# The summing stage of a graph kernel: a ring of eight groups, messages on VectorE, other one-hot shares

## The chip, the cores and the metric

The kernel runs on one core of a Trainium2 chip. The metric is the device time of one execution in microseconds; lower is better. Before the change it is 21456.69 us, the median of three runs (21441.4 to 21559.49).

## The reference

The program is one step of a graph network on 50000 nodes with 16 channels and 850000 edges (two of 400000 random edges each way, and one loop for each node). It layer-normalizes the nodes, runs a first small layer with a weight matrix for each edge type, and then a second layer, which is nearly all of the work:

```
w   = relu(edge_attr @ w1 + b1) @ w2 + b2          # per edge: 256 + 64 weights
msg = [ x[dst] . wa (16 channels),  (x[dst] . wb) outer sh1 (4 x 3 channels) ]
out = segment_mean(msg, src)                        # 28 channels per node
s, v = batch_norm(out)
node1 = segment_mean( (s[dst] . wa' + (v[dst] . sh1) . wb') * c, src )
return x + batch_norm(node1)
```

The change is in how `out` is summed: each edge's message of 28 channels and a constant one (29 numbers) is added to the row of its node.

## The kernel before, in words

The edges are cut into 832 groups of 1024. A first pass over all groups (`edges()`) computes the 16 scalar channels and the 4 gates of every message and scatters them as rows of 74 numbers to `rows_d` in device memory. The place of a row is chosen so that each stretch of 512 rows (a half) holds edges of nodes of one bin only; a bin is 512 nodes, and there are 98. Of some 1700 halves the first 512 are summed beside the last groups of this pass. The others are summed after it in a stage of their own, `sums()`, which is the stage that the change touches. The last pass, `back()`, reads all rows again for the second convolution.

In `sums()` a group is two halves, thus 1024 rows, laid out as 128 partitions by 8 tiles. There are 600 groups, four to a turn of the loop. No planner orders the work: each engine runs its own written-out order and waits on counting semaphores.

- SyncE (`feed_sum`, L667 to L682) waits until the matrix products of the group four before are done (L675, `R.summed`), and then issues two DMAs (L677), one for each half. For each half it first loads the half's number from the table `bin_sb` into a register and turns it into an address (`listed_row`, L643 and L644).
- GpSimd (L835 to L890) builds, for each group in this order, the 4 x 3 vector channels from gates and directions (`vectors`, L844), the two additions of finished sums to `node_sum` (`add`, L869, one for each half of the group three before), and then the second and third parts of the values (`rest`, L851, and `last`, L856). A value is split into three bf16 numbers whose sum is the f32 value: the upper 16 bits of the value, the upper 16 bits of what is left, and again. Each addition loads the half's bin from `bin_sb` into a register first.
- VectorE (L1907 to L1940) builds, for six or five of the eight tiles by turns (`SUM_DVE = (6, 5)`), a one-hot of 512 columns that marks each row's node (`hot_nodes`, L1918), and then sums the three parts of the group two before out of PSUM (`join`, L1925).
- ScalarE (L1377 to L1400) builds the other two or three one-hots, as a square (L1386) and one rectifier over all of them (L1391).
- TensorE (L1103 to L1124) multiplies one-hots by parts, 32 products of 128 x 128 by 87 columns (L1118), into one of four PSUM pairs.

The rows of a group stay in `srow`, a ring of four places, in which the three parts of a value have a tile of rows each. One-hots and PSUM pairs have four places too.

Of the kernel before, what the change touches and what calls it, by code (L numbers as in the profile page):

```python
# [36 lines left out]
P = 128  # L37
# [18 lines left out]
SUM_DVE = (6, 5)  # L56
# [10 lines left out]
def build(nc, N, NG, x, src_cols, dst_cols, typ_cols, vec_cols, dst_row, attr, attr_rows, turn_no,  # L67
# [23 lines left out]
    ETURNS = EARLY // (2 * GPT)  # L91
    assert EARLY % (2 * EPT) == 0 and 2 * EPT * (EBODY - 1) - NB >= EARLY and EARLY <= 32 * 16
    assert K % 4 == 0 and NB <= HB and 5 * NB <= 512 and HCAP <= 16 * P and (HCAP + 1) * HALF <= FAR

# [18 lines left out]
    with ExitStack() as ctx:  # L113
# [252 lines left out]
        v = carve([NB * 4 * SW, GPT * 3 * TPG * ROW])  # L366
        at = 0
        for n in (GPT * TPG * 4 * P // 2, (TPG - min(SUM_DVE)) * 4 * P // 2, 2 * 8 * SW):
            v.append(T_all[:, at:at + n])
            at += n  # L370
        assert at <= TW, at
        srow = v[1].rearrange("p (s q t c) -> p s q t c", s=GPT, q=3, t=TPG)
        supper = v[1].bitcast(BF16).rearrange("p (s q t c w) -> p s q t c w", s=GPT, q=3, t=TPG, w=2)[:, :, :, :, S_AT:S_AT + SW, 1]
        node_hot = v[2].bitcast(BF16).rearrange("p (s t n) -> p s t n", s=GPT, t=TPG)
        node_sq = v[3].bitcast(BF16).rearrange("p (t n) -> p t n", t=TPG - min(SUM_DVE))
# [8 lines left out]
        class EdgeLoop:  # L384


            def __init__(r, name, n):
# [33 lines left out]
                r.far = sem(name + "_far")  # L421
                r.ran = sem(name + "_ran")
                r.half_ran = sem(name + "_half_ran")
# [27 lines left out]
        class SumLoop:  # L451


            def __init__(r):
                r.ld = [sem(f"sum_ld{s}") for s in range(GPT)]
                r.hot = sem("sum_hot")
                r.squared = sem("sum_squared")
                r.hot_too = sem("sum_hot_too")
                r.vec = sem("sum_vec")
                r.rest = sem("sum_rest")  # L460
                r.parted = sem("sum_parted")
                r.summed = sem("sum_summed")
                r.joined = sem("sum_joined")
                r.added = sem("sum_added")

        class HalfLoop:


            def __init__(r):
                r.ld = [sem(f"half_ld{s}") for s in range(4)]  # L470
                r.vec = sem("half_vec")
                r.rest = sem("half_rest")
                r.parted = sem("half_parted")
# [11 lines left out]
        def _(sp):  # L485
# [181 lines left out]
            def feed_sum():  # L667
                R = R_SUM
                turns = sp.value_load(sum_turns[0:1, 1:2], min_val=TURNS - 2 - ETURNS, max_val=STURNS - 2 - ETURNS) + 2

                def turn(it, first=False):
                    for s in range(GPT):
                        g = it * GPT + s
                        if not first:
                            sp.wait_ge(R.summed, g - (GPT - 1))  # L675
                        for h in range(2):
                            sp.dma_start(srow[:, s, 0, 4 * h:4 * h + 4, 0:SUM_IN], rows_d[bass.ds(listed_row(2 * g + h + EARLY), HALF), 0:SUM_IN].rearrange(  # L677
                                "(p t) c -> p t c", t=4)).then_inc(R.ld[s], 16)
# [20 lines left out]
        def _(pool):  # L699
# [136 lines left out]
            def sums():  # L836
                R = R_SUM
                last_turn = pool.value_load(sum_turns[0:1, 1:2], min_val=TURNS - 2 - ETURNS, max_val=STURNS - 2 - ETURNS) + 1
# [3 lines left out]
                def vectors(g, s, it):  # L842
                    pool.wait_ge(R.ld[s], 32 * it + 32)
                    pool.tensor_tensor(srow[:, s, 0, :, VEC_AT:VEC_AT + NV * SH].rearrange("p t (j c) -> p t j c", c=SH),  # L844
                                       srow[:, s, 0, :, GATE_AT:GATE_AT + NV].unsqueeze(3).broadcast_to([P, TPG, NV, SH]),
                                       srow[:, s, 0, :, SH_AT:SH_AT + SH].unsqueeze(2).broadcast_to([P, TPG, NV, SH]),
                                       ALU.mult).then_inc(R.vec, 1)

                def rest(g, s):
                    pool.wait_ge(R.vec, g + 1)  # L850
                    pool.tensor_tensor(srow[:, s, 1, :, S_AT:S_AT + SW], srow[:, s, 0, :, S_AT:S_AT + SW], supper[:, s, 0], ALU.subtract  # L851
                                       ).then_inc(R.rest, 1)

                def last(g, s):
                    pool.wait_ge(R.rest, g + 1)
                    pool.tensor_tensor(srow[:, s, 2, :, S_AT:S_AT + SW], srow[:, s, 1, :, S_AT:S_AT + SW], supper[:, s, 1], ALU.subtract  # L856
                                       ).then_inc(R.parted, 1)

                def add(g, s, first):
                    for h in range(2):  # L860
                        pool.reg_mov(own_bin, pool.value_load(bin_sb[0:1, bass.ds(2 * g + h + EARLY, 1)], min_val=0, max_val=P * HCAP))
                        pool.reg_alu(own_bin, own_bin, P - 1, ALU.bitwise_and)
                        at = pool.snap(own_bin, min_val=0, max_val=NB - 1)
                        if h == 0:
                            pool.wait_ge(R.joined, g + 1)
                        if h or not first:
                            pool.wait_ge(R.added, 2 * g + h)
                        own = node_sum[:, bass.ds(at * (4 * SW), 4 * SW)]
                        pool.tensor_tensor(own, own, node_new[:, s % 2, h, :], ALU.add).then_inc(R.added, 1)  # L869

                def body(it, first):
                    for s in range(GPT):
                        g = it * GPT + s
# [11 lines left out]
                end = last_turn * GPT + (GPT - 1)  # L885
                for i in range(3):
                    add(end - 2 + i, (GPT - 3 + i), False)
# [36 lines left out]
        def _(pe):  # L924
# [85 lines left out]
            def edges():  # L1010
# [3 lines left out]
                def rank(g, s):  # L1014

                    pe.wait_ge(R.hot, g + 1)
                    wait_past(pe, R.ran, g)
# [38 lines left out]
                def half_sums(i, u):  # L1056

                    pe.wait_ge(R_HALF.hot, i + 1)
                    pe.wait_ge(R_HALF.parted, i + 1)
# [43 lines left out]
            def sums():  # L1103
                R = R_SUM
                turns = pe.value_load(sum_turns[0:1, 1:2], min_val=TURNS - 2 - ETURNS, max_val=STURNS - 2 - ETURNS) + 2

                def body(it, first):
                    for s in range(GPT):
                        g = it * GPT + s
# [3 lines left out]
                        if not first:  # L1113
                            pe.wait_ge(R.joined, g - (GPT - 1))
                        for h in range(2):
                            for m in range(4):
                                for t in range(4):
                                    last = pe.matmul(sides[s][:, h, m * 3 * SW:(m + 1) * 3 * SW], node_hot[:, s, 4 * h + t, m * P:(m + 1) * P],  # L1118
                                                     supper[:, s, :, 4 * h + t, :],
# [88 lines left out]
        def _(act):  # L1208
# [168 lines left out]
            def sums():  # L1377
                R = R_SUM
                last_turn = act.value_load(sum_turns[0:1, 1:2], min_val=TURNS - 2 - ETURNS, max_val=STURNS - 2 - ETURNS) + 1

                def hot_nodes(g, s, it, first):
                    act.wait_ge(R.ld[s], 32 * it + 32)
                    wait_past(act, R.hot_too, g)
                    n = SUM_DVE[s % 2]
                    for t in range(n, TPG):
                        last = act.activation(node_sq[:, t - n, :], ids512[:, :], ACT.Square, scale=-1.0, bias=srow[:, s, 0, t, 0:1])  # L1386
                    last.then_inc(R.squared, 1)
                    act.wait_ge(R.squared, g + 1)
                    if not first:
                        act.wait_ge(R.summed, g - (GPT - 1))  # L1390
                    act.activation(node_hot[:, s, n:TPG, :], node_sq[:, 0:TPG - n, :], ACT.Relu, scale=-1.0, bias=ones[:, 0:1]  # L1391
                                   ).then_inc(R.hot_too, 1)

                def body(it, first):
                    for s in range(GPT):
                        hot_nodes(it * GPT + s, s, it, first)
# [62 lines left out]
        def _(dve):  # L1459
# [180 lines left out]
            link(ts(sum_turns[:, 1:2], sum_turns[:, 0:1], -float(ETURNS), None, ALU.add))  # L1640
# [127 lines left out]
            def edges():  # L1768
# [26 lines left out]
                def own_run(g, s):  # L1795

                    dve.wait_ge(R.ranked, g + 1)
                    wait_past(dve, R.ran, g)
                    tt(run0[:, 1], run0[:, 0], pair[:, 0, OHW // 2:OHW // 2 + NB], ALU.add).then_inc(R.half_ran, 1)
                    wait_past(dve, R.idx_ready, g)  # L1800
                    dve.wait_ge(R.half_ran, g + 1)
                    tt(own_slot.rearrange("p (h t b) -> p h t b", h=2, b=NB),
                       pair[:, :, 0:OHW // 2].rearrange("p h (t b) -> p h t b", b=NB),
                       run0.unsqueeze(2).broadcast_to([P, 2, TPG // 2, NB]), ALU.add).then_inc(R.far, 1)
                    dve.wait_ge(R.far, g + 1)
                    tt(run0[:, 0], run0[:, 1], pair[:, 1, OHW // 2:OHW // 2 + NB], ALU.add).then_inc(R.ran, 1)  # L1806
# [7 lines left out]
                def half_vectors(i, u, k):  # L1814
# [4 lines left out]
                       own[:, :, SH_AT:SH_AT + SH].unsqueeze(2).broadcast_to([P, 4, NV, SH]), ALU.mult).then_inc(R_HALF.vec, 1)  # L1819

                def half_rest(i, u, q, signal, done):
                    dve.wait_ge(done, i + 1)
# [3 lines left out]
                       ).then_inc(signal, 1)  # L1826
# [15 lines left out]
                def body(it, first, last, early=False):  # L1842
                    for s in range(EPT):
# [14 lines left out]
                        if early:  # L1858
                            half_rest(i, u, 0, R_HALF.rest, R_HALF.vec)
                        multiply(g, s, 2, f)  # L1860
                        reduce_(g, s, 1, it)
                        if early:
                            half_rest(i, u, 1, R_HALF.parted, R_HALF.rest)
# [43 lines left out]
            def sums():  # L1907
                R = R_SUM
                last_turn = dve.value_load(sum_turns[0:1, 1:2], min_val=TURNS - 2 - ETURNS, max_val=STURNS - 2 - ETURNS) + 1
                link(dve.memset(srow[:, :, 0, :, ONE_AT:ONE_AT + 1], 1.0))  # L1910
                dve.sem_inc(stage_set_up, 1)

                def hot_nodes(g, s, turn, first):
                    dve.wait_ge(R.ld[s], 32 * turn + 32)
                    if not first:
                        dve.wait_ge(R.summed, g - (GPT - 1))
                    for t in range(SUM_DVE[s % 2]):
                        last = ts(node_hot[:, s, t, :], ids512[:, :], srow[:, s, 0, t, 0:1], None, ALU.is_equal)  # L1918
                    last.then_inc(R.hot, 1)

                def join(g, s, first):
                    dve.wait_ge(R.summed, g + 1)
                    if not first:
                        dve.wait_ge(R.added, 2 * g - 2)
                    red(node_new[:, s % 2].rearrange("p h (m c) -> p h m c", m=4),  # L1925
                        sides[s][:, :, 0:12 * SW].rearrange("p h (m q c) -> p h m c q", m=4, q=3), AX, ALU.add
                        ).then_inc(R.joined, 1)

                def body(it, first):
                    for s in range(GPT):  # L1930
                        hot_nodes(it * GPT + s, s, it, first)
# [295 lines left out]
```

## Time and profile before

| what | value |
|---|---|
| time, median of three | 21456.69 us |
| span of the profiled execution | 21426.9 us |
| VectorE busy | 18726.9 us (87%) |
| GpSimd busy | 15260.3 us (71%) |
| TensorE busy | 14864.9 us (69%) |
| ScalarE busy | 11891.7 us (55%) |
| summing stage, first to last load issued | 10587.7 to 12575.5 us |
| groups in it | 600 (1200 loads) |

The profile shows one execution; its span, from the first to the last instruction, is some 30 us under the median of the times. SyncE has no busy share on the page, since instructions that issue DMAs or work on registers are not counted as busy; its load must be read from the times of its DMA issues. The mean duration of an instruction on VectorE counts its wait for the memory port, and neighbours overlap by some 0.08 us, so the busy time of a group of rows is under count times mean.

### The profile page before, as it was taken

What the parts mean: (1) busy time and instruction counts of PE and PEld (TensorE: products, weight loads), DVE (VectorE), ACT (ScalarE), POOL (GpSimd) and SP (SyncE); (2) the same over time, 40 slices, a digit from 0 to 9 for tenths busy, and PEclk for the clock granted to TensorE, in tenths of its full rate; (3) what the DMA queues carried; (4) which work ended last, traced back from release to release, by engine and by line L of the source; (5) the groups of instructions that cost most, each with busy time, mean ns of one, the idle gap of its engine ahead of it and who ended that gap; (6) DMA issues with size and microseconds to landing.
All of it is one profiled execution on the core that took longest, in us unless ns stands there. A gap on an engine that the chain in (4) does not pass through costs nothing. (4 is left out here: it accounts for less than half of the span.)

```text
span 21426.9 us, 431318 instructions
## 1 busy us (share of the span) xinstructions
PE 14864.9 (69%) x100949; PEld 8460.1 (39%) x100949; DVE 18726.9 (87%) x34632; ACT 11891.7 (55%) x25942; POOL 15260.3 (71%) x17363
## 2 busy tenths in 40 slices
PE   6555777777777777777666647777777777777775
PEld 2553333333443444444466633333333333333332
DVE  8338888889999989999888889999999999999999
ACT  1003444447888888888899954444444444444443
POOL 0775777777777777777777757777777777777776
PEclk6777888788888888888766667777777777777777
DMA  5223333333333333333222222222222222222222
GB/s 169 73 70 109 104 104 106 106 104 101 102 106 102 101 102 107 101 101 103 83 32 32 32 37 42 42 41 42 41 42 42 42 42 42 42 41 42 41 42 38
DMA packets 1980248, 1527.91 MB, mean 71 GB/s; under 512 B 1365171, under 2 KB 1761203, under 8 KB 1924053
## 3 DMA queue, kind: packets, MB, share of 16 engines
q1 hardware_dynamic: 1496774, 1074.38, 17.9%
q0 software_dynamic: 461632, 418.91, 9.4%
q10 hardware_dynamic: 21456, 31.22, 0.4%
q14 instruction: 356, 2.92, 0.0%
q8 instruction: 30, 0.49, 0.0%
HBM read 1174.25 MB, written 348.96 MB: 71 GB/s over the span
## 5 line engine op out<-in xcount | busy, mean ns | idle before, releaser
L795 POOL DMA_INDIRECT rows_d<-arena x6656 | 6514.1, 979 | 2478.3 <-issue 1922.4
L702 POOL DMA_INDIRECT arena<-s_tab,arena x6848 | 6489.7, 948 | 2241.2 <-issue 1826.6
L1052 PE MATMUL wide<-w,arena 64*128 64x320 f32 x13312 | 2862.0, 538 | 1709.7 <-DVE arena L1783 1698.3
L1152 PE MATMUL wide<-w,arena 64*128 64x320 f32 x13696 | 3579.0, 631 | 412.1 <-DVE arena L1964 354.7
L1417 ACT ACTIVATE arena<-duo,b 128x512 f32<-128x512 f32 x856 | 588.1, 687 | 4703.1 <-PE duo L1143 4691.7
L1964 DVE TENSOR_TENSOR arena<-wide,arena 128x640 f32<-128x640 f32 x3424 | 2811.3, 821 | 378.7 <-PE wide L1152 229.6
L1792 DVE TENSOR_REDUCE arena<-arena 128x40 f32<-128x640 f32 x3328 | 2691.2, 809 | 219.0 <-DMA rows_d<-arena 218.9
L1973 DVE TENSOR_REDUCE arena<-arena 128x32 f32<-128x640 f32 x3424 | 2770.9, 809 | 0.0
L1783 DVE TENSOR_TENSOR arena<-wide,arena 128x640 f32<-128x640 f32 x3328 | 2700.2, 819 | 64.6 <-PE wide L1052 28.3
L1052 PEld LDWEIGHTS wide<-w,arena 64*128 64x128 f32 x13312 | 1235.4, 213 | 2888.5 <-DVE arena L1783 2598.3
L1163 PE MATMUL pair<-arena 128*128 128x192 bf16 x6848 | 847.6, 276 | 2033.3 <-ACT arena L1430 1131.4
L1152 PEld LDWEIGHTS wide<-w,arena 64*128 64x128 f32 x13696 | 1462.8, 249 | 1735.0 <-DVE arena L1964 1372.6
L1423 ACT ACTIVATE arena<-ids,arena 128x128 bf16<-128x128 f16 x6848 | 2082.0, 389 | 0.1
L1305 ACT ACTIVATE arena<-bins,arena 128x98 bf16<-128x98 f32 x6656 | 1864.0, 362 | 0.0
L1163 PEld LDWEIGHTS pair<-arena 128*128 128x128 bf16 x6848 | 608.5, 107 | 2496.5 <-issue 1544.8
L1996 DVE TENSOR_TENSOR arena<-arena,pair 128x1536 bf16<-128x1536 bf16 x856 | 1491.7, 1743 | 0.0
L1918 DVE TENSOR_SCALAR T<-ids,arena 128x512 bf16<-128x512 f16 x3300 | 1241.6, 441 | 283.0 <-DMA arena<-rows_d 277.0
L1143 PE MATMUL duo<-arena,w 128*128 128x512 f32 x1712 | 1382.2, 899 | 0.7 <-ACT arena L1411 0.7
L1031 PE MATMUL duo<-arena,w 128*128 128x512 f32 x1664 | 1362.0, 912 | 0.0
L1386 ACT ACTIVATE T<-ids,arena 128x512 bf16<-128x512 f16 x1500 | 984.4, 713 | 170.3 <-DMA arena<-rows_d 138.1
L1019 PE MATMUL pair<-T,tri 128*128 128x490 bf16 x1664 | 551.5, 417 | 742.4 <-DVE T L1806 714.9
L1298 ACT ACTIVATE arena<-duo,b 128x512 f32<-128x512 f32 x832 | 566.4, 681 | 851.0 <-PE duo L1031 849.4
(257 smaller groups left out, 26031.3 us busy)
## 6 DMA issues: line engine op xcount, KB each, us to landing
arena<-rows_d SPq DMA_DIRECT2D x1712, 148.0 KB
arena<-in_attr SPq DMA_DIRECT2D x208, 1024.0 KB
T<-rel SPq DMA_DIRECT2D x208, 1024.0 KB
arena<-in_attr_rows SPq DMA_DIRECT2D x208, 768.0 KB
arena<-s_tab,arena POOLq DMA_INDIRECT x6848
rows_d<-arena POOLq DMA_INDIRECT x6656
arena<-rows_d SPq DMA_DIRECT2D x1200, 52.0 KB, 2.3
T<-rows_d SPq DMA_DIRECT2D x512, 52.0 KB
```

The costliest lines, as they stand in the source:

```text
L702: pool.indirect_dma_start(out=dst_, out_offset=None, in_=tab, in_offset=bass.IndirectOffsetOnAxis(ap=idx, axis=0)).then_inc(signal, 16)
L795: pool.indirect_dma_start(out=rows_d, out_offset=bass.IndirectOffsetOnAxis(ap=ui[:, s % GPT, t:t + 1], axis=0), in_=M[:, s % GPT, t, :], i ...
L1052: last = pe.matmul(wide[k % 2][:, j, 0:WN], hT[half, s % 2, k * P:(k + 1) * P], w2_sb[0][half, :], start=True, stop=True)
L1152: last = pe.matmul(wide[k % 2][:, j, 0:WN], bhT[half, s % 2, k * P:(k + 1) * P], w2_sb[1][half, :], start=True, stop=True)
L1163: last = pe.matmul(pair[:, s % 2, h * 12 * NS:(h + 1) * 12 * NS], bhot[:, s % 2, 4 * h + t, :], bspread[:, s % 2, 4 * h + t].rearrange("p ...
L1305: last = act.activation(bin_sq[:, t * NB:(t + 1) * NB], bins98[:, 0:NB], ACT.Square, scale=-1.0, bias=sd[:, s, t:t + 1])
L1423: last = act.activation(bsq[:, t, :], ids512[:, 0:P], ACT.Square, scale=-1.0, bias=brow[:, s, t, POS_AT:POS_AT + 1])
L1783: tt(prod[:, k % 2].rearrange("p t (j i) -> p t j i", i=I), wide[k % 2][:, :, 0:WN].rearrange("p t (j i) -> p t j i", i=I), xg[:, s % GPT, ...
L1792: red(M[:, s % GPT, k:TPG:4, GATE_AT:GATE_AT + J], prod[:, k % 2].rearrange("p t (j i) -> p t j i", i=I), AX, ALU.add).then_inc(R.red, 1)
L1964: tt(bprod[:, k % 2].rearrange("p t (j i) -> p t j i", i=I), wide[k % 2][:, :, 0:WN].rearrange("p t (j i) -> p t j i", i=I), bxg[:, s, 2 * ...
L1973: red(bmsg[:, s % 2, 2 * k:2 * k + 2, 0, :], bprod[:, k % 2].rearrange("p t (j i) -> p t j i", i=I), AX, ALU.add).then_inc(R.red, 1)
L1996: tt(bspread[:, s % 2], bupper[:, s % 2].rearrange("p t q c -> p t (q c)").unsqueeze(2).broadcast_to([P, TPG, 4, 3 * NS]), bblk[:, s % 2]. ...
```

## The change

`SRING = 2 * GPT = 8` is the new number of places in the ring of loaded rows and of groups in a turn of the loop on every engine of the stage; one-hots and PSUM pairs keep four places. SyncE's wait is for the group eight before. The three parts of a value lie side by side in one row of 98 numbers (`HROW`), where before each had a tile of rows. The multiplication for the vector channels goes from GpSimd to VectorE, which does it first in each group. GpSimd's order in a group becomes: first addition, `rest`, second addition, `last`. VectorE builds six one-hots of every group and ScalarE two. VectorE's one-hot compares `signed_ids - slot` with -256, where `signed_ids` is the column number minus 256 in bf16; before it compared the column number in f16 with the slot. The number of turns is computed anew for turns of eight. In two other loops some semaphores that are counted up in a fixed order become one (`run_step`, `part_step`); the waits there stand where they stood.

```
-SUM_DVE = (6, 5)
+SUM_DVE = 6
+    SRING = 2 * GPT
 # SyncE
-                    for s in range(GPT):
+                    for s in range(SRING):
-                            sp.wait_ge(R.summed, g - (GPT - 1))
+                            sp.wait_ge(R.summed, g - (SRING - 1))
 # GpSimd, one group
-                        vectors(g, s, it)
-                        if not (first and s < 3):
-                            add(g - 3, (s - 3) % GPT, first)
+                        if adds:
+                            add(g - 3, 0, (s - 3) % SRING, first and s == 3)
                         rest(g, s)
+                        if adds:
+                            add(g - 3, 1, (s - 3) % SRING, False)
                         last(g, s)
 # ScalarE: n = SUM_DVE
-                    n = SUM_DVE[s % 2]
+                    n = SUM_DVE
 # VectorE
+                link(ts(signed_ids, ids512[:, :], -2.0 * P, None, ALU.add))
+                def vectors(g, s, it):
+                    dve.wait_ge(R.ld[s], 32 * it + 32)
+                    own = srow[:, s]
+                    tt(own[:, :, VEC_AT:VEC_AT + NV * SH].rearrange("p t (j c) -> p t j c", c=SH),
+                       own[:, :, GATE_AT:GATE_AT + NV].unsqueeze(3).broadcast_to([P, TPG, NV, SH]),
+                       own[:, :, SH_AT:SH_AT + SH].unsqueeze(2).broadcast_to([P, TPG, NV, SH]), ALU.mult).then_inc(R.vec, 1)
-                    for t in range(SUM_DVE[s % 2]):
-                        last = ts(node_hot[:, s, t, :], ids512[:, :], srow[:, s, 0, t, 0:1], None, ALU.is_equal)
+                    for t in range(SUM_DVE):
+                        last = ts(node_hot[:, s % GPT, t, :], signed_ids, srow[:, s, t, 0:1], -2.0 * P, ALU.subtract, ALU.is_equal)
-                    for s in range(GPT):
-                        hot_nodes(it * GPT + s, s, it, first)
+                    for s in range(SRING):
+                        vectors(it * SRING + s, s, it)
+                        hot_nodes(it * SRING + s, s, first)
                         if not (first and s < 2):
-                            join(it * GPT + (s - 2), (s - 2) % GPT, first)
+                            join(it * SRING + (s - 2), (s - 2) % SRING, first and s < 4)
```

## Rows read from the trace of the kernel before

**Rows 1.** Idle by releaser, 10590 to 12585 us: total, times, longest.
```profile
DVE T L1918 <- DMA arena<-rows_d: 277.0, 462, 5.4
POOL arena L869 <- POOL arena L869: 305.0, 599, 0.9
PE duo L1118 <- POOL arena L856: 283.0, 150, 33.4
```
**Rows 2.** SyncE's own waits, 5000 to 9000 us; the summing stage has none.
```profile
SPq L643 <- PE duo L1065: 1485.2, 217, 11.1
SPq L592 <- ACTq L1359: 1135.1, 92, 14.7
```
**Rows 3.** SyncE's instructions by line, 10600 to 12570 us: ns min/median/max, first and last.
```profile
L677 SPq DMA_DIRECT2D arena<-rows_d x1188: 542/543/581, 10600.3 to 12569.3; - x198
L643 SPq TENSOR_LOAD <-bin_sb x1187: 263/268/282, 10601.0 to 12568.4; - x198
```
**Rows 4.** Timeline of SyncE's issues (start us, us): first turn, then single ones.
```profile
10587.77 10.96 SPq L677 DMA_DIRECT2D arena<-rows_d  x8
...
11502.21 0.57 SPq L677 DMA_DIRECT2D arena<-rows_d  x1
...
11505.43 0.54 SPq L677 DMA_DIRECT2D arena<-rows_d  x1
11508.63 0.54 SPq L677 DMA_DIRECT2D arena<-rows_d  x1
...
11511.75 0.54 SPq L677 DMA_DIRECT2D arena<-rows_d  x1
...
11515.49 0.57 SPq L677 DMA_DIRECT2D arena<-rows_d  x1
```
**Rows 5.** Timeline of VectorE, groups with six one-hots.
```profile
11519.47 1.94 DVE L1918 TENSOR_SCALAR T<-ids,arena 128x512 bf16<-128x512 f16 x6 [1.07 <-DMA arena<-rows_d]
11521.33 0.87 DVE L1925 TENSOR_REDUCE T<-wide 128x232 f32<-128x696 f32 x1
...
11525.84 2.32 DVE L1918 TENSOR_SCALAR T<-ids,arena 128x512 bf16<-128x512 f16 x6 [0.47 <-DMA arena<-rows_d]
11528.08 0.87 DVE L1925 TENSOR_REDUCE T<-duo 128x232 f32<-128x696 f32 x1
11528.91 0.93 DVE L1918 TENSOR_SCALAR T<-ids,arena 128x512 bf16<-128x512 f16 x2
```
**Rows 6.** Timeline, narrow stretches: one-hots alone and beside GpSimd's additions.
```profile
11506.67 0.60 DVE L1918 TENSOR_SCALAR T<-ids,arena 128x512 bf16<-128x512 f16 x2
11506.93 0.60 DVE L1918 TENSOR_SCALAR T<-ids,arena 128x512 bf16<-128x512 f16 x2
11507.32 0.49 POOL L869 TENSOR_TENSOR arena<-arena,T 128x116 f32 x1 [0.73 <-issue]
11507.45 0.52 DVE L1918 TENSOR_SCALAR T<-ids,arena 128x512 bf16<-128x512 f16 x1
...
11502.44 0.73 POOL L856 TENSOR_TENSOR arena<-arena 128x232 f32<-128x232 f32 x1
11502.66 0.66 DVE L1918 TENSOR_SCALAR T<-ids,arena 128x512 bf16<-128x512 f16 x1
```
**Rows 7.** Timeline of GpSimd, one group's order.
```profile
11524.80 0.43 POOL L869 TENSOR_TENSOR arena<-arena,T 128x116 f32 x1 [0.64 <-POOL arena L869]
11525.18 0.57 POOL L851 TENSOR_TENSOR arena<-arena 128x232 f32<-128x232 f32 x1
...
11526.37 0.41 POOL L844 TENSOR_TENSOR arena<-arena 128x96 f32<-128x96 f32 x1
```
**Rows 8.** VectorE's instructions by line: ns min/median/max.
```profile
L1918 DVE TENSOR_SCALAR T<-ids,arena x3300: 333/444/769, 10591.6 to 12579.5; 128x512 bf16<-128x512 f16 x195
L1925 DVE TENSOR_REDUCE T<-wide x300: 865/869/884, 10606.1 to 12583.8; 128x232 f32<-128x696 f32 x150
L1774 DVE TENSOR_SCALAR arena<-T,spare x244: 485/486/735, 2500.0 to 4992.4; 128x1024 bf16<-128x1024 bf16 x122
L1801 DVEq EVENT_SEMAPHORE  x831: 21/21/21, 1724.7 to 10554.3; - x167
```
**Rows 9.** VectorE's nearest rows to the added work: timeline in the pass before.
```profile
10509.69 0.20 DVE L1817 TENSOR_TENSOR T<-T 128x48 f32<-128x48 f32 x1
10509.81 0.81 DVE L1783 TENSOR_TENSOR arena<-wide,arena 128x640 f32<-128x640 f32 x1
```
**Rows 10.** Groups by line: one operation (L1528) and two (L1530) in an instruction.
```profile
L1528 DVE TENSOR_SCALAR arena<-arena 128x416 int32<-128x416 f32 x16 | 6.0, 376 | 0.5
L1530 DVE TENSOR_SCALAR arena<-arena 128x416 f32<-128x416 f32 x16 | 6.0, 377 | 0.6
```
**Rows 11.** Timeline of ScalarE and TensorE, one group each.
```profile
11513.00 1.33 ACT L1386 ACTIVATE T<-ids,arena 128x512 bf16<-128x512 f16 x2
11514.45 1.15 ACT L1391 ACTIVATE T<-T,ones 128x1024 bf16<-128x1024 bf16 x1
11513.33 2.53 PE L1118 MATMUL pair<-arena,T 128*128 128x87 bf16 x32 [0.75 <-POOL arena L856]
```

More of the change, by code:

```diff
@@ L420, in __init__ @@
                 r.ranked = sem(name + "_ranked")
-                r.far = sem(name + "_far")
-                r.ran = sem(name + "_ran")
-                r.half_ran = sem(name + "_half_ran")
+                r.run_step = sem(name + "_run_step")
         class BackLoop:
@@ L454, in __init__ @@
             def __init__(r):
-                r.ld = [sem(f"sum_ld{s}") for s in range(GPT)]
+                r.ld = [sem(f"sum_ld{s}") for s in range(SRING)]
                 r.hot = sem("sum_hot")
@@ L470, in __init__ @@
                 r.ld = [sem(f"half_ld{s}") for s in range(4)]
-                r.vec = sem("half_vec")
-                r.rest = sem("half_rest")
-                r.parted = sem("half_parted")
+                r.part_step = sem("half_part_step")
                 r.squared = sem("half_squared")
@@ L855, in last @@
                     pool.wait_ge(R.rest, g + 1)
-                    pool.tensor_tensor(srow[:, s, 2, :, S_AT:S_AT + SW], srow[:, s, 1, :, S_AT:S_AT + SW], supper[:, s, 1], ALU.subtract
+                    own, at = srow[:, s], S_AT + SW
+                    pool.tensor_tensor(own[:, :, at + SW:at + 2 * SW], own[:, :, at:at + SW], supper[:, s, :, at:at + SW], ALU.subtract
                                        ).then_inc(R.parted, 1)
[L859 to L869, printed above, removed]
@@ L871, in body, with add @@
-                def body(it, first):
-                    for s in range(GPT):
-                        g = it * GPT + s
-                        vectors(g, s, it)
-                        if not (first and s < 3):
-                            add(g - 3, (s - 3) % GPT, first)
+                def add(g, h, s, first):
+                    pool.reg_mov(own_bin, pool.value_load(bin_sb[0:1, bass.ds(2 * g + h + EARLY, 1)], min_val=0, max_val=P * HCAP))
+                    pool.reg_alu(own_bin, own_bin, P - 1, ALU.bitwise_and)
+                    at = pool.snap(own_bin, min_val=0, max_val=NB - 1)
+                    if h == 0:
+                        pool.wait_ge(R.joined, g + 1)
+                    if h or not first:
+                        pool.wait_ge(R.added, 2 * g + h)
+                    own = node_sum[:, bass.ds(at * (4 * SW), 4 * SW)]
+                    pool.tensor_tensor(own, own, node_new[:, s % 2, h, :], ALU.add).then_inc(R.added, 1)
@@ L877, in body @@
+                def body(it, first):
+                    for s in range(SRING):
+                        g = it * SRING + s
+                        adds = not (first and s < 3)
+                        if adds:
+                            add(g - 3, 0, (s - 3) % SRING, first and s == 3)
                         rest(g, s)
+                        if adds:
+                            add(g - 3, 1, (s - 3) % SRING, False)
                         last(g, s)
@@ L884, in sums @@
                     body(it, False)
-                end = last_turn * GPT + (GPT - 1)
+                end = last_turn * SRING + (SRING - 1)
                 for i in range(3):
-                    add(end - 2 + i, (GPT - 3 + i), False)
+                    for h in range(2):
+                        add(end - 2 + i, h, SRING - 3 + i, False)
             def back():
@@ L1016, in rank @@
                     pe.wait_ge(R.hot, g + 1)
-                    wait_past(pe, R.ran, g)
+                    wait_past(pe, R.run_step, 3 * g)
                     for h in range(2):
@@ L1058, in half_sums @@
                     pe.wait_ge(R_HALF.hot, i + 1)
-                    pe.wait_ge(R_HALF.parted, i + 1)
+                    pe.wait_ge(R_HALF.part_step, 3 * i + 3)
                     if not isinstance(i, int) or i >= 1:
@@ L1104, in sums @@
                 R = R_SUM
-                turns = pe.value_load(sum_turns[0:1, 1:2], min_val=TURNS - 2 - ETURNS, max_val=STURNS - 2 - ETURNS) + 2
+                turns = pe.value_load(sum_turns[0:1, 1:2], min_val=SFEW - 2, max_val=SMANY - 2) + 2
                 def body(it, first):
-                    for s in range(GPT):
-                        g = it * GPT + s
+                    for s in range(SRING):
+                        g = it * SRING + s
                         pe.wait_ge(R.hot, g + 1)
@@ L1112, in body @@
                         pe.wait_ge(R.parted, g + 1)
-                        if not first:
+                        if not (first and s < GPT):
                             pe.wait_ge(R.joined, g - (GPT - 1))
@@ L1383, in hot_nodes @@
                     wait_past(act, R.hot_too, g)
-                    n = SUM_DVE[s % 2]
+                    n = SUM_DVE
                     for t in range(n, TPG):
-                        last = act.activation(node_sq[:, t - n, :], ids512[:, :], ACT.Square, scale=-1.0, bias=srow[:, s, 0, t, 0:1])
+                        last = act.activation(node_sq[:, t - n, :], ids512[:, :], ACT.Square, scale=-1.0, bias=srow[:, s, t, 0:1])
                     last.then_inc(R.squared, 1)
                     act.wait_ge(R.squared, g + 1)
-                    if not first:
+                    if not (first and s < GPT):
                         act.wait_ge(R.summed, g - (GPT - 1))
-                    act.activation(node_hot[:, s, n:TPG, :], node_sq[:, 0:TPG - n, :], ACT.Relu, scale=-1.0, bias=ones[:, 0:1]
+                    act.activation(node_hot[:, s % GPT, n:TPG, :], node_sq[:, 0:TPG - n, :], ACT.Relu, scale=-1.0, bias=ones[:, 0:1]
                                    ).then_inc(R.hot_too, 1)
                 def body(it, first):
-                    for s in range(GPT):
-                        hot_nodes(it * GPT + s, s, it, first)
+                    for s in range(SRING):
+                        hot_nodes(it * SRING + s, s, it, first)
                 act.wait_ge(stage_set_up, 2)
@@ L1639, in _ @@
             link(ts(sum_turns[:, 0:1], tot[:, 0:1], MAGIC, -MAGIC, ALU.add, ALU.add))
-            link(ts(sum_turns[:, 1:2], sum_turns[:, 0:1], -float(ETURNS), None, ALU.add))
+            link(ts(tot[:, 1:2], after[:, HB - 1:HB], 0.5 / SRING, -EARLY * 0.5 / SRING - 1.5 - 0.25 / SRING, ALU.mult, ALU.add))
+            link(ts(sum_turns[:, 1:2], tot[:, 1:2], MAGIC, -MAGIC, ALU.add, ALU.add))
             dve.sem_inc(laid_out, 1)
@@ L1858, in body @@
                         if early:
-                            half_rest(i, u, 0, R_HALF.rest, R_HALF.vec)
+                            half_rest(i, u, 0)
                         multiply(g, s, 2, f)
@@ L1862, in body @@
                         if early:
-                            half_rest(i, u, 1, R_HALF.parted, R_HALF.rest)
+                            half_rest(i, u, 1)
                         own_run(g, s)
@@ L1908, in sums, with hot_nodes @@
                 R = R_SUM
[L1909 to L1910 removed]
+                last_turn = dve.value_load(sum_turns[0:1, 1:2], min_val=SFEW - 2, max_val=SMANY - 2) + 1
+                link(dve.memset(srow[:, :, :, ONE_AT:ONE_AT + 1], 1.0))
                 dve.sem_inc(stage_set_up, 1)
[L1913 to L1915 removed]
+                link(ts(signed_ids, ids512[:, :], -2.0 * P, None, ALU.add))
[5 more added lines that the diff above has]
+                       own[:, :, SH_AT:SH_AT + SH].unsqueeze(2).broadcast_to([P, TPG, NV, SH]), ALU.mult).then_inc(R.vec, 1)
+                def hot_nodes(g, s, first):
+                    if not (first and s < GPT):
                         dve.wait_ge(R.summed, g - (GPT - 1))
[L1917 to L1918 removed]
+                    for t in range(SUM_DVE):
+                        last = ts(node_hot[:, s % GPT, t, :], signed_ids, srow[:, s, t, 0:1], -2.0 * P, ALU.subtract, ALU.is_equal)
                     last.then_inc(R.hot, 1)
@@ L1925, in join @@
                     red(node_new[:, s % 2].rearrange("p h (m c) -> p h m c", m=4),
-                        sides[s][:, :, 0:12 * SW].rearrange("p h (m q c) -> p h m c q", m=4, q=3), AX, ALU.add
+                        sides[s % GPT][:, :, 0:12 * SW].rearrange("p h (m q c) -> p h m c q", m=4, q=3), AX, ALU.add
                         ).then_inc(R.joined, 1)
                 def body(it, first):
-                    for s in range(GPT):
-                        hot_nodes(it * GPT + s, s, it, first)
+                    for s in range(SRING):
+                        vectors(it * SRING + s, s, it)
+                        hot_nodes(it * SRING + s, s, first)
                         if not (first and s < 2):
-                            join(it * GPT + (s - 2), (s - 2) % GPT, first)
+                            join(it * SRING + (s - 2), (s - 2) % SRING, first and s < 4)
                 body(0, True)
```

64 lines of the change are left out of this document (31 added, 33 removed).

## The prediction

> **What bounds the kernel now.** I read the page's slices first, to find the stage, and then only views of that stage. The waits by releaser name three suspects [rows 1]: VectorE is idle 277 us for the loads, GpSimd's second addition 305 us behind its first, and TensorE 283 us on one PSUM pair alone for GpSimd's `last`. The ring, the parted additions and the moved multiplication answer these rows one by one. None of them is the bound. SyncE's own waits decide: in the pass before, SyncE waits 1485 us for the products of a half [rows 2], and over the summing stage the same view has no row at all. SyncE never finds the ring full. Its 1188 issues from 10600.3 to 12569.3 us are 1969.0 / 1187 = 1.659 us apart, 3.318 us for a group [rows 3], and 600 groups of that are the stage. What fills the time is its own sequence for each half: the table load of 0.27 us, register work and the issue of 0.54 us. A turn of four groups takes 11515.49 - 11502.21 = 13.28 us; the steps from group to group are 3.22, 3.20, 3.12 and, over the loop's end, 3.74 us [rows 4]. So the stage runs at SyncE's pace, and the other engines wait for loads behind it.
>
> **The change part by part.**
>
> *The ring of eight.* A deeper ring takes away a wait for places, and SyncE has none. What it does bring is half as many loop ends. The turn becomes 3.22 + 5 x 3.20 + 3.12 + 3.74 = 26.08 us for eight groups, 3.26 for one. That is SyncE's new pace and the floor of the stage: (3.318 - 3.26) x 600 = 35 us less, if nothing else is slower. The groups stay 600, as 75 turns of eight instead of 150 of four. The side-by-side parts change no size in any instruction.
>
> *GpSimd.* It loses the multiplication of 0.41 us [rows 7] and, with the additions apart, most of the 0.64 us between them, since the second one's bin can be loaded while `rest` runs. Its work for a group is 2 x 0.43 + 2 x 0.57 = 2.0 us and some waiting for the port. All of this is off the bound: worth nothing by itself.
>
> *ScalarE and TensorE.* ScalarE does two one-hots of every group: 1.33 + 1.15 us, with the gap between them 2.6 us [rows 11]; before, every second group had three. TensorE needs at most 2.53 us for a group [rows 11]. Both stay under 3.26 and cost nothing.
>
> *VectorE, which becomes the late one.* Its group is now one multiplication, six one-hots and one reduction, with no idle time needed between them. Bare of GpSimd:
> one-hots start 0.26 us apart when nothing disturbs them (11506.67, 11506.93) [rows 6], so six are 1.56 us. The reduction, start to next start, is 11528.91 - 11528.08, some 0.8 us [rows 5]; I take 0.79, its 0.87 less the overlap of 0.08 that one-hots show too (0.34 long, 0.26 apart). The multiplication is not in this trace at 96 elements. From below it is the 0.12 us after which the 48-element one is followed [rows 9], from above GpSimd's own 0.41 us [rows 7]. I take 0.17: the near row and 48 more elements at the pace at which 640 take 0.81 us (0.06 us, rounded to 0.05). Sum: 0.17 + 1.56 + 0.79 = 2.52 us.
>
> To this comes what GpSimd holds up. A one-hot that meets an addition takes 0.52 us instead of 0.34, and one that meets `last` 0.66 [rows 6]: 0.18 and 0.32 us lost. `rest` is the same instruction on other columns, so 0.32 too. The reduction out of PSUM is not held up: it is 865 to 884 ns in all its 300 executions into one pair, where the one-hots spread from 333 to 769 [rows 8]. In the kernel before, part of GpSimd's work falls beside the reduction or into VectorE's wait for loads. A six-one-hot group shows it: 1.86 us from the first one-hot to the reduction in one, 2.24 in the next [rows 5], that is 0.30 and 0.68 over 1.56. After the change GpSimd is tied to VectorE's beat from both ends. Its first addition waits for a reduction, the last thing that VectorE does in a group, and `rest` waits for the multiplication, the first thing it does in the next. Counted from the start of the multiplication, the additions, `rest` and `last` then run from about 0.1 to 2.5 us (2.0 us of work, some 0.4 of waiting), and the one-hots from 0.17 to 2.7. All four meet one-hots: 2 x 0.18 + 2 x 0.32 = 1.00 us. The group becomes 2.52 + 1.00 = 3.52 us, above SyncE's 3.26. Nothing gives it back: SyncE runs ahead until the ring is full and VectorE never waits again.
>
> The Trainium skill (GPSIMD Engine Reference, section 1, Specifications) says that GpSimd's memory interface is shared with VectorE, and that contention comes with VectorE instructions in a two-port mode or with two SBUF inputs. The unmoved reduction and the stretched one-hots agree. By that rule the new multiplication, with its two SBUF inputs, would be held up or hold GpSimd too, which no row here prices; if it took one more delay of an addition's size, the sum would be 3.70 us.
>
> *The one-hot's new form.* Nothing in the trace has bf16 columns, two operations and a scalar for each row at once. The nearest rows say no change. With one operation and bf16 columns 1024 elements take 0.485 us; if f16 were read at half that rate, 512 would take as long, and they take 0.34 [rows 8]. So f16 is no slower, and there is nothing to gain. An instruction with two operations takes 377 ns where one with one takes 376 [rows 10]. The bounds: 0.145 us more for each if the form halved the rate (0.485 - 0.34), and as a lower end half of that less. I take zero.
>
> *The merged semaphores.* A wait in that loop is one event of 21 ns [rows 8] before and after; the counts are three times as high, which the loop's registers carry. Zero, at most one such event more for each of 832 groups and three waits, 52 us.
>
> **Sum.** (3.52 - 3.318) x 600 = 121 us. The profiled span of 21426.9 becomes some 21548 us; the median, 30 us above the span, 21457 + 121 = 21578 us.
>
> **Rivals.**
> *SyncE stays the bound.* If VectorE's group, port delays included, comes out under 3.26 us, the stage is 35 us shorter: 21422 us. That decides at 3.26 - 2.52 = 0.74 us of delay in a group. For it speaks that VectorE has 0.30 and 0.68 in the two groups shown, thus under 0.74; against it that the new order leaves GpSimd no place outside the one-hots. This is the case on the other side.
> *One delay falls away.* If one addition or so meets the reduction, the group is 3.34 us, 13 us more in all: 21470 us.
> *The new one-hot loses its rate.* 6 x 0.145 = 0.87 us more for each group, 4.39 us: 643 us more, 22100 us. Against it stand the rows on two operations.
> *The change does what its rows suggest.* If the loads, and not SyncE's issuing, were what VectorE waits for, the longest engine beside VectorE, ScalarE with 2.7 us, could come to count; with VectorE at its bare 2.52 the stage would lose 0.6 x 600 = 370 us, 21090 us. It needs SyncE to be faster than its first turn, in which eight issues without any wait take 10.96 us, 1.4 us or more for each [rows 4], and is all but excluded.
>
> **How the numbers follow.** A measurement of this kernel can tell some 0.5%, 107 us, from no change. Chances: the forecast 0.56, with its own range of 3.45 to 3.62 us for a group, 79 to 181 us more, 21536 to 21638; SyncE's pace 0.26; one delay less 0.11; the lost rate 0.04; the great gain 0.03. The forecast's case lies over 107 us (3.50 us for a group) about two times in three, 0.38, and with the lost rate 0.42 slower. Faster is the great gain alone, 0.03, and 0.01 for what was not thought of. The rest, 0.54, is within 0.5%. The range reaches from SyncE's pace less 20 us for the scatter of runs, 21400, to the forecast's upper end and 20 us, 21660.
>
> **What would show it.** The stage's 600 groups should take 3.45 to 3.62 us each. VectorE should have no idle time for loads in it, and the DMA row of its waits should be all but gone. SyncE's own waits should now have a row for the products (`R.summed`) in this stage. The one-hots' mean should rise over 441 ns and their shortest stay at about 0.33 us. GpSimd should show idle time before the first addition, released by VectorE's reduction. Wrong would be a stage at 3.26 us with VectorE still idle for loads (SyncE), or shortest one-hots near 0.2 or 0.48 us (the form).

## The result

The changed kernel takes 21564.38 us (median of five runs, 21543.63 to 21634.76) where the one before takes 21457.66 beside it: a ratio of 1.0048, 95% interval 1.003 to 1.0067. It is 107 us slower; 121 were forecast (21578 us).

The profiled execution has a span of 21562.0 us, 135 more than before. The summing stage, from the first load's issue to VectorE's last reduction, went from 10587.7 to 12583.8 us (1996 us) to 10575.0 to 12692.3 (2117 us): 121 us more. The other 14 us lie outside it: the pass before ended 13 us earlier and the part behind took 27 us longer, within what runs of one kernel differ by (91 us here).

Stretch of 500 us inside the stage, busy time of each engine, TensorE's granted clock, DMA share and GB/s; first the kernel before:

```profile
11000.00:11500.00 500.00, 339.51 (x4816) 313.34 (x4813) 429.27 (x978) 452.07 (x527) 365.68 (x754) 0.64 0.27 32
```

and the changed one:

```profile
11000.00:11500.00 500.00, 358.78 (x4548) 330.92 (x4547) 500.00 (x1137) 352.55 (x427) 301.67 (x568) 0.50 0.25 30
```

Behind the comma stand TensorE's products, its weight loads, VectorE, ScalarE and GpSimd. VectorE, the third, is busy 500.00 of 500 us. ScalarE (452 to 353) and GpSimd (366 to 302) got the room that the change gives them, and it is worth nothing.

The waits by releaser in the changed kernel, 10640 to 12700 us (total, times, longest), which answer [rows 1]:

```profile
POOL arena L862 <- DVE T L1931: 811.6, 583, 1.4
PE wide L1114 <- DVE T L1924: 284.2, 292, 1.0
...
POOL arena L862 <- POOL arena L862: 3.2, 5, 0.9
```

The three rows of before are gone or next to nothing. VectorE has no wait for loads, TensorE none for `last`, and the second addition hardly waits behind the first any more (305 us before, 3.2 now). The others wait for VectorE instead: GpSimd's first addition (L862) for the reduction (L1931), TensorE for the one-hots (L1924). SyncE's own waits in the same stage, which answer [rows 2], now exist:

```profile
SPq L642 <- PE wide L1114: 80.1, 268, 0.4
SPq L642 <- PE pair L1114: 40.6, 133, 0.4
SPq L642 <- PE duo L1114: 24.6, 67, 0.4
```

One group of the changed kernel in order of time, VectorE and GpSimd (start us, us), which answers [rows 5, 7]:

```profile
11500.31 0.24 DVE L1916 TENSOR_TENSOR arena<-arena 128x96 f32<-128x96 f32 x1
11500.47 2.64 DVE L1924 TENSOR_SCALAR T<-T,arena 128x512 bf16<-128x512 bf16 x6
11500.57 0.53 POOL L862 TENSOR_TENSOR arena<-arena,T 128x116 f32 x1 [1.39 <-DVE T L1931]
11501.07 0.62 POOL L844 TENSOR_TENSOR arena<-arena 128x232 f32<-128x232 f32 x1
11501.65 0.47 POOL L862 TENSOR_TENSOR arena<-arena,T 128x116 f32 x1
11502.08 0.62 POOL L850 TENSOR_TENSOR arena<-arena 128x232 f32<-128x232 f32 x1
...
11503.03 0.87 DVE L1931 TENSOR_REDUCE T<-duo 128x232 f32<-128x696 f32 x1
...
11503.83 0.24 DVE L1916 TENSOR_TENSOR arena<-arena 128x96 f32<-128x96 f32 x1
```

The next multiplication starts 3.52 us after this one. The first one-hot follows 0.16 us behind the multiplication, the reduction 2.56 us behind the first one-hot, the next group 0.80 us behind the reduction. GpSimd's four operations (L862, `rest` at L844, L862, `last` at L850) all lie inside the one-hots, and then it is idle for 1.39 us. The six one-hots one by one (narrow stretches) show who met whom, and answer [rows 6]:

```profile
11500.73 0.52 DVE L1924 TENSOR_SCALAR T<-T,arena 128x512 bf16<-128x512 bf16 x1
11501.17 0.66 DVE L1924 TENSOR_SCALAR T<-T,arena 128x512 bf16<-128x512 bf16 x1
11501.75 0.52 DVE L1924 TENSOR_SCALAR T<-T,arena 128x512 bf16<-128x512 bf16 x1
11502.19 0.66 DVE L1924 TENSOR_SCALAR T<-T,arena 128x512 bf16<-128x512 bf16 x1
```

The first and the last one-hot take their shortest time, 0.34 us; these four, in turn beside an addition, `rest`, an addition and `last`, take 0.18 and 0.32 us more. That is 1.00 us for each group. Over the stage (ns min/median/max), which answers [rows 8]:

```profile
L1924 DVE TENSOR_SCALAR T<-T,arena x3600: 339/518/729, 10579.1 to 12689.2; 128x512 bf16<-128x512 bf16 x190
L1916 DVE TENSOR_TENSOR arena<-arena x600: 241/243/259, 10578.9 to 12686.8; 128x96 f32<-128x96 f32 x150
L1931 DVE TENSOR_REDUCE T<-wide x300: 868/870/882, 10594.6 to 12692.3; 128x232 f32<-128x696 f32 x150
```

600 multiplications from 10578.9 to 12686.8 us are 2107.9 / 599 = 3.519 us apart. The shortest one-hot is as long as before; the median is that of one that met an addition.

### The profile page after: what moved, and what is told of

Read it like the earlier page. It is cut to its first block and busy times, and to the rows that moved or that the text cites. A ratio compares the mean times of both kernels' runs of the same rounds, so it can differ in the third digit from the quotient of the medians.

```text
span 21562.0 us, 431668 instructions
## 1 busy us (share of the span) xinstructions
PE 15028.2 (70%) x100949; PEld 8593.6 (40%) x100949; DVE 19121.3 (89%) x35534; ACT 11579.5 (54%) x25642; POOL 15048.9 (70%) x16763
## 5 line engine op out<-in xcount | busy, mean ns | idle before, releaser
L1924 DVE TENSOR_SCALAR T<-T,arena 128x512 bf16<-128x512 bf16 x3600 | 1584.2, 506 | 0.0
L1140 PE MATMUL duo<-arena,w 128*128 128x512 f32 x1712 | 1401.4, 911 | 0.7 <-ACT arena L1408 0.7
L1027 PE MATMUL duo<-arena,w 128*128 128x512 f32 x1664 | 1392.5, 932 | 0.0
L862 POOL TENSOR_TENSOR arena<-arena,T 128x116 f32 x1200 | 592.3, 494 | 838.6 <-DVE T L1931 832.5
```

The costliest lines, as they stand in the source:

```text
L1140: pe.matmul(banks[0][:, :], w1_sb[1][:, :], bea[:, s % 2, :], start=True, stop=True).then_inc(R.hid, 1)
L1924: last = ts(node_hot[:, s % GPT, t, :], signed_ids, srow[:, s, t, 0:1], -2.0 * P, ALU.subtract, ALU.is_equal)
```

## Experiments

The theory has two halves. Before the change, SyncE's own sequence of look-ups and issues sets the pace of the stage (3.318 us for a group). After it, VectorE does, because GpSimd's four operations each hold up a one-hot. The rivals: loads came late because the ring was full; or VectorE's own new work, not GpSimd's, makes the 3.52 us. Each experiment ran beside the kernel before: that took 21449.84 us beside the first and the last two described here, and 21464.39 beside the other four.

**More work on SyncE, in the kernel before.**

```
                         sp.wait_ge(R.summed, g - (GPT - 1))
+                    listed_row(2 * g + EARLY)          # a look-up whose result is not used
                     for h in range(2):
```

> The kernel before the change, with one more look-up of a half's place on SyncE for each group (a table load and its register work, no DMA). Theory (SyncE's own sequence bounds the stage): every group takes the 0.9 us more that one look-up takes, 4.2 us, and the run 540 us more, about 22000. Rival (GpSimd, or the landing of loads, bounds it and SyncE has slack): no change, 21464.

Measured: 21805.04 us, ratio 1.0159 (1.0134 to 1.0184). SyncE's issues and VectorE's wait for loads in it:

```profile
L678 SPq DMA_DIRECT2D arena<-rows_d x871: 542/544/577, 10700.5 to 12399.4; - x175
...
DVE T L1919 <- DMA arena<-rows_d: 533.8, 435, 1.9
```

1698.9 / 870 x 2 = 3.91 us for a group, 0.59 more, and the run is 355 us longer, 0.59 for each of 600 groups. SyncE's own waits have no row in this stretch: it has no slack at all. The step was smaller than the 0.9 us expected: a look-up whose result is not used leaves out the address arithmetic of the DMA that would follow. The size of the look-up was misjudged, the reading was not: what is added on SyncE is added to the stage.

**The ring of eight alone.** The ring and the side-by-side layout stay; the rest is as before.

```
-SUM_DVE = 6
+SUM_DVE = (6, 5)
 # GpSimd: vectors, add, add, rest, last; VectorE: one operation on f16 columns
```

> The ring of eight alone, with the side-by-side layout; GpSimd's order, the multiplication on GpSimd, the shares (6, 5) and the f16 one-hot as before the change. Theory (SyncE's own sequence is the bound before): SyncE still has no wait in the stage, a group takes 3.26 to 3.30 us instead of 3.318, 10 to 35 us less than before in all (21423 to 21448), and VectorE still waits for loads. Rival (the loads came late because the ring was full): with eight places the waits for loads go, a group falls to what ScalarE and GpSimd need, about 3.1 us, and the time by 100 us or more.

Measured: 21421.44 us, ratio 0.9978 (0.9967 to 0.9989).

```profile
L676 SPq DMA_DIRECT2D arena<-rows_d x1104: 542/543/563, 10700.7 to 12499.9; - x184
...
DVE T L1925 <- DMA arena<-rows_d: 218.5, 464, 1.1
```

1799.2 / 1103 x 2 = 3.262 us for a group, and SyncE's own waits have no row here either. Of the gain of 43 us, (3.318 - 3.262) x 600 = 34 is that of half as many loop ends; the rest is within the interval (24 to 71 us). VectorE still waits for loads with eight places as it did with four. So the ring was never what made them late, and by itself it makes nothing slower.

**The additions together again, in the changed kernel.**

```
                             add(g - 3, 0, (s - 3) % SRING, first and s == 3)
-                        rest(g, s)
-                        if adds:
                             add(g - 3, 1, (s - 3) % SRING, False)
+                        rest(g, s)
                         last(g, s)
```

> The changed kernel with one part undone: GpSimd does both additions one behind the other, then rest and last. Theory (each GpSimd operation that meets one-hots delays VectorE): the look-up between the two additions, some 0.6 us, pushes last behind the one-hots, beside the reduction; VectorE's group falls from 3.52 by 0.32 to 3.20 us, so SyncE's 3.26 bounds it, 150 us less than the changed kernel, about 21410. Rival (VectorE's group is long through its own instructions, whatever GpSimd does beside them): 3.52 us, same as the changed kernel, or more if the parted additions were worth their 0.6 us on GpSimd.

Measured: 21427.25 us, ratio 0.9983 (0.9974 to 0.9992). SyncE's issues, then one group, GpSimd and the reduction:

```profile
L676 SPq DMA_DIRECT2D arena<-rows_d x1104: 542/543/564, 10699.7 to 12499.0; - x184
...
11501.65 0.49 POOL L862 TENSOR_TENSOR arena<-arena,T 128x116 f32 x1 [0.47 <-issue]
...
11502.70 0.43 POOL L862 TENSOR_TENSOR arena<-arena,T 128x116 f32 x1 [0.56 <-POOL arena L862]
11503.09 0.62 POOL L844 TENSOR_TENSOR arena<-arena 128x232 f32<-128x232 f32 x1
11503.20 0.87 DVE L1930 TENSOR_REDUCE T<-wide 128x232 f32<-128x696 f32 x1
11503.79 0.57 POOL L850 TENSOR_TENSOR arena<-arena 128x232 f32<-128x232 f32 x1
```

The gap of 0.56 us between the additions, which the change was to remove, is back, and 137 us of the time are gone with it (129 against a copy of the changed kernel that ran beside it, the one with the old one-hot below). The gap pushes `last` (L850) beside the reduction. In this kernel loads are issued 3.263 us apart for a group, and SyncE's own waits have no row: its pace again. So with this one edit the change is slower than before, and without it some 37 us faster. The multiplication on VectorE and the share of six were not tried by themselves; this kernel has them, the one with the ring alone does not, and both run at SyncE's pace.

**The changed kernel with a wait more.** To show that it is the place of `last` and not some other effect of the order, only this is added:

```
                     pool.wait_ge(R.rest, g + 1)
+                    pool.wait_ge(R.hot, g + 1)         # in last()
```

> The changed kernel with a wait added: GpSimd's last waits until VectorE's six one-hots of the group are done. Theory of the port: last runs beside the reduction, which it does not delay, VectorE's group is 3.20 us and SyncE's 3.26 bounds it: 150 us less than the changed kernel, about 21410, although a wait was added. Rival (VectorE's own work is the bound): 3.52 us as it is, or longer by what the wait costs GpSimd.

Measured: 21390.05 us, ratio 0.9972 (0.9962 to 0.9982).

```profile
L676 SPq DMA_DIRECT2D arena<-rows_d x1104: 542/543/564, 10699.8 to 12498.6; - x184
...
11501.79 0.87 DVE L1932 TENSOR_REDUCE T<-wide 128x232 f32<-128x696 f32 x1
11502.02 0.57 POOL L851 TENSOR_TENSOR arena<-arena 128x232 f32<-128x232 f32 x1 [0.56 <-DVE T L1925]
...
11502.58 0.24 DVE L1917 TENSOR_TENSOR arena<-arena 128x96 f32<-128x96 f32 x1
```

`last` stands 0.56 us for the one-hots, runs in 0.57 instead of 0.62 us beside the reduction, and neither is held up. Loads come at 3.262 us for a group, SyncE's pace. The stage, first to last issue, is 1953.4 us here and in the kernel with the additions together; that the whole is some 37 us faster than that one lies outside the stage and has no explanation here.

**The old one-hot, in the changed kernel.**

```
-  ts(node_hot[...], signed_ids, srow[:, s, t, 0:1], -2.0 * P, ALU.subtract, ALU.is_equal)
+  ts(node_hot[...], ids512[:, :], srow[:, s, t, 0:1], None, ALU.is_equal)
```

> The changed kernel with the one-hot as before: one operation on f16 columns. Theory: the form costs the same, 3.52 us a group, within 20 us of the changed kernel (21564). Rival (the new form is faster or slower): the group moves by six times its difference, 0.4 us or more for half or double rate, 250 us or more.

Measured: 21556.46 us, ratio 1.0043 (1.003 to 1.0057).

```profile
L1924 DVE TENSOR_SCALAR T<-ids,arena x3600: 339/518/740, 10578.7 to 12689.7; 128x512 bf16<-128x512 f16 x190
```

The same 339 and 518 ns as with bf16 and two operations. The form is worth nothing in either direction.

**Towards a faster kernel: two issuers.** With `last` late, VectorE's 3.20 us lies under SyncE's 3.26. Here ScalarE issues the second half's load of each group.

```
 # SyncE
-                        for h in range(2):
+                        for h in range(1):
 # ScalarE, in hot_nodes, four groups ahead
+                    row = listed(2 * (g + GPT) + 1 + EARLY)      # between squares and rectifier
+                    load((s + GPT) % SRING, row)                 # behind the rectifier
```

> The kernel in which last waits for the one-hots, and ScalarE issues the second half's load of each group, four groups ahead, its look-up beside its squares and its issue beside its rectifier. Theory: SyncE needs 1.6 us for a group and no longer bounds; VectorE's own 3.20 us does (0.17 + 1.56 + 0.79 + 0.32 + 2 x 0.18), 36 us less than with last alone late, about 21355. Rival (ScalarE pays the issue in full, 2.7 + 1.5 us for a group): 4.2 us, some 560 us more.

Measured: 21365.39 us, ratio 0.9962 (0.9942 to 0.9983).

```profile
L676 SPq DMA_DIRECT2D arena<-rows_d x530: 542/543/569, 10699.6 to 12398.4; - x177
...
SPq L642 <- PE wide L1115: 414.4, 264, 2.7
```

1698.8 / 529 = 3.211 us for a group, (3.262 - 3.211) x 600 = 31 us less in the stage than with `last` alone late. SyncE now has time to wait, and VectorE is busy in every microsecond (500.00 of 500); ScalarE does the issues between its own operations without setting the pace.

**Both subtractions late.** In addition:

```
                     pool.wait_ge(R.vec, g + 1)
+                    pool.wait_ge(R.hot, g + 1)         # in rest()
 # and the order add, add, rest, last
```

> As with two issuers, but rest waits for the one-hots too, and the two additions come first, one behind the other. Theory of the port: both subtractions begin beside the reduction; of their holds only some 0.23 us reaches the next multiplication; the additions still meet one-hots, 2 x 0.18. VectorE's group 0.17 + 1.56 + 0.79 + 0.36 + 0.23 = 3.11 us, 54 us less than with rest beside the one-hots. Rival (GpSimd's own chain, now waiting twice on VectorE, becomes the bound): 3.3 us or more, slower than with two issuers.

Measured: 21297.64 us, ratio 0.9925 (0.9907 to 0.9944).

```profile
L676 SPq DMA_DIRECT2D arena<-rows_d x544: 542/543/569, 10701.6 to 12398.6; - x182
...
11500.17 0.74 POOL L852 TENSOR_TENSOR arena<-arena 128x232 f32<-128x232 f32 x1
11500.40 0.66 DVE L1945 TENSOR_SCALAR T<-T,arena 128x512 bf16<-128x512 bf16 x1
...
11506.17 0.57 POOL L845 TENSOR_TENSOR arena<-arena 128x232 f32<-128x232 f32 x1
11506.41 0.45 DVE L1937 TENSOR_TENSOR arena<-arena 128x96 f32<-128x96 f32 x1
```

1697.0 / 543 = 3.125 us for a group (3.11 expected). It is the fastest of all, 152 us under the kernel before, of which (3.318 - 3.125) x 600 = 116 lie in the stage. That the sum came out is luck in part, for its terms did not. `last` (L852) was expected beside the reduction; it runs behind it and holds up a one-hot in every group (the second and third row), 0.33 us. Only one of the two additions meets one-hots, 0.20 us, where 0.36 was expected of both. `rest` (L845) does run beside the reduction, and where it starts late the multiplication behind takes 0.45 instead of 0.24 us (the last row); with a few one-hots that it meets this makes 0.07 us on the mean. That is 0.60 us for each group, counted over the groups from 10700 to 12380 us, where 0.36 + 0.23 = 0.59 was expected. The added waits did little: GpSimd stood for them 6 times in 600 groups, being late by its own look-ups. From 10700 to 12400 us GpSimd waits for no other engine, and VectorE never sits idle; so the rival, that GpSimd's own chain sets the pace, is not excluded, though at 3.125 us and not at the 3.3 or more that it was priced at.

## Why the prediction was right

*SyncE as the bound before.* Shown: by its pace, by the row that its waits do not have, and by the look-up added to it, which cost its 0.59 us in every group.

*The ring and SyncE's new pace.* Forecast 3.26 us; the three kernels with the ring in which nothing else bounds run at 3.262, 3.263 and 3.262.

*VectorE's bare sum.* Forecast 0.17 + 1.56 + 0.79; the group above has 0.16 for the multiplication and 0.80 for the reduction. The multiplication, which no row of before showed, was estimated from the 48-element one within 0.01 us; that the two small misses cancel is luck. The sum of 3.70 us, in which the multiplication too meets GpSimd's work, did not come up: GpSimd is idle beside it (241 to 259 ns in all 600). Beside a subtraction it is held up indeed, as the last experiment shows (0.45 us).

*The port.* Forecast 2 x 0.18 + 2 x 0.32 = 1.00 us for each group, all four inside the one-hots; measured 2.56 - 1.56 = 1.00, by the four one-hots of 0.52 and 0.66 us. The two kernels in which `last` changes its place take its 0.32 us off, and the pace falls to SyncE's. The Trainium skill (SBUF — State Buffer, section "SBUF: two separate sides") calls the shared port pair an exclusive lock that the winner holds for the whole instruction. The runs agree. The four one-hots that were held up end at 11501.25, 11501.83, 11502.27 and 11502.85, each some 0.15 us behind the end of the operation beside it (11501.10, 11501.69, 11502.12, 11502.70), whether that took 0.47 or 0.62 us. So it is in every kernel of this record: all 15846 one-hots over 0.40 us in the nine traces, 2393 of them in the changed kernel, end 0.14 to 0.16 us behind a GpSimd operation. A one-hot loses less than the operation's whole time because it starts later, here by 0.10 to 0.16 us, and because some 0.19 of its 0.34 us pass while it waits (0.34 - 0.15). The prediction did not use this; it took 0.18 and 0.32 as the rows of before had them.

*That `rest` costs what `last` does.* It had hardly met a one-hot before. Measured 0.66 for both.

*The form of the one-hot and the merged semaphores at zero.* The first is shown by the experiment. The second was not tried by itself; the kernel with the ring alone keeps the merged semaphores and is faster than before by what the loop ends give, with no sign of a cost.

*The total.* 121 us were forecast and 121 measured in the stage of the profiled run; the medians differ by 107, with an interval of 64 to 144 us, so that the two figures are equal to the microsecond is chance. The most likely rival, SyncE staying the bound, failed at the point given for it: 1.00 us of delay where 0.74 would have been its limit.

*What was not foreseen.* That one of the change's own parts, the parted additions, decided over loss or gain. The prediction said that no place outside the one-hots was left to GpSimd, but did not say that the old order would have left one for `last`.

## What to carry to other kernels

When every engine seems to wait a little for another, look at the queue that issues the loads: time its issues over a long stretch, and see whether its own waits have any row. An operation taken off one engine's gap is not free if it then runs beside another engine's port: ask not only how long GpSimd works but beside which VectorE instruction, and put its work beside one that it does not hold up, here the reduction out of PSUM (866 to 884 ns in the kernel where `last` ran beside it). A wait that moves work to such a place can make a kernel faster. Afterwards look in the trace whether the wait takes effect: in the last experiment it hardly did.

## What the runs showed of the hardware

- Issuing a load of 512 short rows with an address from a table costs SyncE 1.6 us, of which the issue is 0.54; the landing takes 2.3. The Trainium skill (DMA: Bandwidth & Descriptors, section "Issuing engines are not separate DMA queues") says that issuing from several engines saves only the issue time, usually small beside the DMA. Here that time was the bound, and with a second issuer it went out of the way (3.26 to 3.21 us for a group, where VectorE took over).
- TensorE's granted clock in the stage is 0.50 in the changed kernel, the lower of its two levels, and 0.64 on the mean before. TensorE is busy longer (359 against 340 of 500 us) with fewer products (4548 against 4816): the 32 of a group now come once every 3.52 us, each time behind a wait of some 1.0 us for VectorE, and take 2.5 us. It costs nothing here: ScalarE and SyncE wait for these products (537 and 145 us in the stage) and have the time, and VectorE, which sets the pace, waits 1.1 us in all.
